# A chain of 64 GRU steps on eight cores: two PSUM banks for the n gate, no 1 - z, and the pick matrix built on GpSimd

## The chip, the cores and the metric

The kernel runs on the eight cores of one Trainium2 chip. Each core works by itself. The time is that of the slowest core, in microseconds on the device; a profile is one execution, and its page shows the core with the longest span.

## The reference, cut to what matters

```
h  = relu(layernorm(x))                        # x: 64 graphs of 128 nodes with 128 features
# layer 0: one weight matrix W [128, 128], carried through the 64 graphs in order
score     = h[t] @ p / |p|;  vals, idx = top_k(score, 128)
x_hat     = h[t][idx] * tanh(vals)             # all 128 rows, sorted by score and scaled
r = sigmoid(x_hat @ Wir.T + bir + W @ Whr.T + bhr)
z = sigmoid(x_hat @ Wiz.T + biz + W @ Whz.T + bhz)
n = tanh(x_hat @ Win.T + bin + r * (W @ Whn.T + bhn))
W = (1 - z) * n + z * W
x[t] += adj[t] @ (h[t] @ W)
# layers 1 to 3 on each graph alone: a recurrence over its nodes, an MLP, a graph convolution
```

Every core computes the whole chain of 64 steps, since W of one graph needs W of the graph before it. Of the graphs themselves a core finishes eight, every eighth one of its chain.

## The kernel before, in words

The engines' programs are written out by hand and meet only in semaphores; an engine runs its own instructions in the order written. In the first stage each engine's program is a `pipeline`: round s issues, for each entry (lag, step) of a list, that step for graph s - lag. So the list sets the order of work within a round, and the lags set by how many rounds a piece runs ahead. The GRU steps have the lag `GRU = 9`, `UN = 4` buffers hold what is computed ahead of them.

Ahead of the GRU, for each graph: `stats_a` and `aggregate_a` (VectorE) take mean and variance, `rstd_a` (GpSimd, for two graphs at a time) the power -0.5, `mean_rstd_a` (VectorE) the bias mean x rstd, `relu_a` (ScalarE) writes h_a, `score_a` (VectorE) the scores, `spread` (TensorE) turns the scores into a row for all partitions in PSUM, `rank` (VectorE) counts for each node the greater scores, `tanh_score` (ScalarE) writes th, `picks` (VectorE, a tensor_scalar with two scalars per partition) builds the matrix pick that holds th where the column is the node's rank, `pick_rows` (TensorE) multiplies it with h_a, and `copy_xa` (ScalarE) brings the product xa to SBUF.

A GRU step: r_s is a sigmoid (ScalarE) of bank 0, which sums the product of xa, that of zw_s (z x W of the last step, `gru_kept`) and that of m_s ((1 - z) x n of the last step, `gru_state`); so r does not wait for W itself, which is m_s + zw_s. `gate_n` (hn_s) and `gate_n2` (pre_s) on VectorE read bank 2, n_s is a tanh (ScalarE), z_s a sigmoid of bank 1, `omz_s` its 1 - z on ScalarE, zw_s = z_s x w_s is made on GpSimd (`gate_z`), m_s = omz_s x n_s and w_s = m_s + zw_s on VectorE. All are 128 x 128 in float32; a float32 matmul stands in the trace as two records.

Beside it run, in some rounds: on own graphs (every eighth) the product with the adjacency (`pick_rows`), `turn_w`, `layer0`, `x1`, `stats_b`, `turn_h`, `copy_ht`; and preparations of layer 1 and 3 (`prep_chains` and `chain_copies` for each of two lanes, row sums, scaled adjacencies, masks on GpSimd). Layers 1 to 3 follow the chain and are the same in both kernels.

## Time and profile before

| what | us |
|---|---|
| median of 3 runs (lowest, highest) | 294.45 (294.45, 295.93) |
| the profiled execution's own time | 294.31 |
| its span on the slowest core, core 6 | 292.4 |
| spans of the eight cores | 281.3 to 292.4 |
| first and last of the 64 r gates on core 6 start at | 16.9 and 178.1 |
| TensorE, VectorE, ScalarE, GpSimd busy over the span | 273.0, 218.4, 212.3, 94.8 |

How to read it: the profiled execution is 0.14 us from the median and its time is its span plus 1.9 us. Busy times are shares of the whole span, over stages with different limits. The 64 r gates mark the first stage; what follows them is left alone by the change.

### The profile page before, as it was taken

What the parts mean: (1) busy time and instruction counts of PE and PEld (TensorE: products, weight loads), DVE (VectorE), ACT (ScalarE), POOL (GpSimd) and SP (SyncE); (2) the same over time, 40 slices, a digit from 0 to 9 for tenths busy, and PEclk for the clock granted to TensorE, in tenths of its full rate; (3) what the DMA queues carried; (4) which work ended last, traced back from release to release, by engine and by line L of the source; (5) the groups of instructions that cost most, each with busy time, mean ns of one, the idle gap of its engine ahead of it and who ended that gap; (6) DMA issues with size and microseconds to landing.
All of it is one profiled execution on the core that took longest, in us unless ns stands there. A gap on an engine that the chain in (4) does not pass through costs nothing. (4 is left out here: it accounts for less than half of the span.)

```text
span 292.4 us, 8122 instructions; the slowest of 8 cores (281.3 to 292.4 us)
## 1 busy us (share of the span) xinstructions
PE 273.0 (93%) x2097; PEld 255.5 (87%) x2097; DVE 218.4 (75%) x1061; ACT 212.3 (73%) x807; POOL 94.8 (32%) x209
## 2 busy tenths in 40 slices
PE   5899999999999999999999996799899899897994
PEld 5699998999899999999999995799799799796883
DVE  2579999999898898898999874255555555567595
ACT  1569898998899999999999784455564355452873
POOL 3337343436537444443444121100000000041682
PEclk9999999999999999999999999599999999997999
...
GB/s 133 225 212 197 1 3 1 82 25 16 64 3 1 2 3 2 2 2 1 3 2 2 0 2 2 0 2 0 8 17 0 3 21 0 11 13 2 2 2 80
DMA packets 18911, 8.45 MB, mean 29 GB/s; under 512 B 4373, under 2 KB 18856, under 8 KB 18856
## 3 DMA queue, kind: packets, MB, share of 16 engines
...
q10 hardware_dynamic: 964, 0.46, 0.6%
q8 instruction: 22, 0.36, 0.5%
...
## 5 line engine op out<-in xcount | busy, mean ns | idle before, releaser
L1181 PE MATMUL bank<-xa_s,w_t 128*128 128x128 f32 x384 | 69.1, 287 | 0.7 <-DVE pre_s L900 0.3
L1181 PEld LDWEIGHTS bank<-xa_s,w_t 128*128 128x128 f32 x384 | 58.0, 201 | 2.3 <-DVE pre_s L900 1.1
L507 POOL TENSOR_TENSOR zw_s<-z_s,w_s 128x128 f32<-128x128 f32 x64 | 29.2, 457 | 69.6 <-ACT z_s L618 69.4
L1181 PE MATMUL bank<-w_s,w_t 128*128 128x128 f32 x258 | 44.3, 295 | 0.0
L1181 PEld LDWEIGHTS bank<-w_s,w_t 128*128 128x128 f32 x258 | 34.3, 194 | 1.4 <-DVE w_s L914 0.2
L632 ACT ACTIVATE h_a<-x_res,rs_a 128x128 f32<-128x128 f32 x64 | 30.8, 483 | 5.2 <-DVE rs_a L867 5.2
L743 ACT ACTIVATE r<-bank 128x128 f32<-128x128 f32 x40 | 11.1, 277 | 32.3 <-PE bank L1181 32.3
L894 DVE SCALAR_TENSOR_TENSOR hn_s<-bank,bcol,r_s 128x128 f32<-128x128 f32 x64 | 22.3, 349 | 12.5 <-ACT r_s L609 8.0
L535 POOL TENSOR_TENSOR x_res<-x_res,h_own 128x256 f32<-128x256 f32 x4 | 3.0, 777 | 75.7 <-DMA h_own<-h_rows 75.7
L1181 PE MATMUL bank<-m_s,w_t 128*128 128x128 f32 x126 | 26.9, 296 | 0.0
L468 POOL TENSOR_TENSOR rs_a<-rs_a,mhalf 128x2 f32<-128x2 f32 x32 | 25.6, 798 | 2.5
L1224 PE MATMUL bank<-pick,h_a 128*128 128x128 f32 x128 | 25.2, 280 | 0.0
L1181 PE MATMUL bank<-zw_s,w_t 128*128 128x128 f32 x126 | 24.9, 280 | 0.0
L618 ACT ACTIVATE z_s<-bank,z_bias 128x128 f32<-128x128 f32 x64 | 23.6, 368 | 1.3 <-PE bank L1181 0.9
L1185 PE MATMUL bank<-ident,gate_in 128*128 128x128 f32 x120 | 23.1, 277 | 0.7 <-ACT gate_in L700 0.7
L880 DVE SCALAR_TENSOR_TENSOR junk<-bank,score,below 128x128 f32<-128x128 f32 x64 | 22.1, 346 | 1.5 <-PE bank L1216 1.4
L900 DVE SCALAR_TENSOR_TENSOR pre_s<-bank,bcol,hn_s 128x128 f32<-128x128 f32 x64 | 22.4, 350 | 1.0
L609 ACT ACTIVATE r_s<-bank 128x128 f32<-128x128 f32 x64 | 17.8, 279 | 7.2 <-PE bank L1181 6.2
L852 DVE BATCH_NORM_STATS2 st_a<-x_res 128x6 f32<-128x128 f32 x64 | 18.4, 289 | 5.9 <-DMA x_res<-in_x_dram 5.9
L626 ACT ACTIVATE n_s<-pre_s 128x128 f32<-128x128 f32 x64 | 19.7, 308 | 3.1 <-DVE pre_s L900 1.7
L889 DVE TENSOR_SCALAR pick<-iota,cnt,th 128x128 f32<-128x128 f32 x64 | 21.8, 340 | 0.0
L621 ACT ACTIVATE omz_s<-z_s 128x128 f32<-128x128 f32 x64 | 19.8, 310 | 2.0
...
## 6 DMA issues: line engine op xcount, KB each, us to landing
...
```

The costliest lines, as they stand in the source:

```text
L468: g_.tensor_tensor(rs_a[:, both, 1:2], rs_a[:, both, 0:1], mhalf[:, 0:2].rearrange("p (a b) -> p a b", b=1), ALU.pow).then_inc(rsA, 1)
L507: g_.tensor_tensor(zw_s[:, :], z_s[:, :], w_s[:, t % 2, :], ALU.mult).then_inc(zo_done, 1)
L618: a.activation(z_s[:, :], bZ[:, 0:P], ACT.Sigmoid, bias=z_bias[:, t:t + 1]).then_inc(z_done, 1)
L621: a.activation(omz_s[:, :], z_s[:, :], ACT.Copy, scale=-1.0, bias=1.0).then_inc(omz_done, 1)
L632: a.activation(h_a[:, u, :], x_res[:, t, :], ACT.Relu, bias=rs_a[:, u, 2:3], scale=rs_a[:, u, 1:2]).then_inc(hA, 1)
L880: v.scalar_tensor_tensor(out=junk[:, 1, u, :], in0=bSB[:, 0:P], scalar=score[:, u, :], in1=below[:, :], op0=ALU.subtract, op1=ALU.is_gt, a ...
L889: v.tensor_scalar(pick[:, u, :], iota[:, :], cnt[:, u, :], th[:, u, :], ALU.is_equal, ALU.mult).then_inc(pick_done, 1)
L894: v.scalar_tensor_tensor(out=hn_s[:, :], in0=bN[:, P:2 * P], scalar=bcol[:, 5:6], in1=r_s[:, :], op0=ALU.add, op1=ALU.mult).then_inc(hn_do ...
L900: v.scalar_tensor_tensor(out=pre_s[:, :], in0=bN[:, 0:P], scalar=bcol[:, 2:3], in1=hn_s[:, :], op0=ALU.add, op1=ALU.add).then_inc(pre_done, 1)
L1181: return mm(out_, l, r, start=start, stop=True, skip_group_check=True)
L1185: return mm(out_, in_, ident[:, :], start=start, stop=True, is_transpose=True, skip_group_check=True)
L1224: ins = mm(bXA[:, 0:P], h_a[:, u, :], pick[:, u, :], start=True, stop=True)
```

## The change

It does seven things. The n gate's two products go to banks 2 and 7 in turn, so the one for the next step may be written while this step's is read; the layer-0 output moves from bank 7 into a free quarter of bank 6. `spread` stands ahead of the next r gate's products on TensorE. 1 - z is no longer made: m_s becomes (z - 1) x n, W = zw_s - m_s, and the r gate's product with m_s takes a negated copy of its weights. `mean_rstd_a` moves from between hn_s and pre_s to behind w_s and the scores. The tanh of the scores is taken for two graphs at once. The copies of the two lanes' chain products are one copy of 256 columns. And `picks` moves from VectorE to GpSimd, one round later, behind zw_s; the GRU's lag becomes 10 and UN becomes 6.

```
-UN = 4
+UN = 6
-        GRU = 9
+        GRU = 10
+        bN = (bN0, bN1)
...
+            def picks(t):                                       # now in the GpSimd program
+
+                u = t % UN
+                pool.wait_ge(rk, t + 1)
+                pool.wait_ge(th_done, t // 2 + 1)
+                need(pool, xa_ps, t - UN + 1)
+                g_.tensor_scalar(pick[:, u, :], iota[:, :], cnt[:, u, :], th[:, u, :], ALU.is_equal, ALU.mult).then_inc(pick_done, 1)
...
-            pipeline(T, [(GRU, gate_z), (GRU + 5, own(rstd_b)),
+            pipeline(T, [(GRU, gate_z), (7, picks), (GRU + 5, own(rstd_b)),
                          (1, second(rstd_a)), (3, pool_norm), (0, clear_links),
...
+                a.activation(whr_neg[:, :], w_t[:, W_HH, :], ACT.Copy, scale=-1.0).then_inc(s_neg, 1)
...
                 a.activation(z_s[:, :], bZ[:, 0:P], ACT.Sigmoid, bias=z_bias[:, t:t + 1]).then_inc(z_done, 1)
-                act.wait_ge(z_done, t + 1)
-                need(act, m_done, t)
-                a.activation(omz_s[:, :], z_s[:, :], ACT.Copy, scale=-1.0, bias=1.0).then_inc(omz_done, 1)
...
-                a.activation(th[:, t % UN, :], score[:, t % UN, :], ACT.Tanh, scale=rpn[:, 0:1]).then_inc(th_done, 1)
+                a.activation(th[:, both, :], score[:, both, :], ACT.Tanh, scale=rpn[:, 0:1]).then_inc(th_done, 1)
...
-                        a.activation(power[:, lane, hop % 2, :], src, ACT.Copy).then_inc(s_pow[lane], 1)
+                    a.activation(flat(power[:, hop % 2, :, :]), src, ACT.Copy).then_inc(s_pow, 1)
...
-                v.tensor_tensor(m_s[:, :], omz_s[:, :], n_s[:, :], ALU.mult).then_inc(m_done, 1)
+                v.scalar_tensor_tensor(out=m_s[:, :], in0=z_s[:, :], scalar=1.0, in1=n_s[:, :], op0=ALU.subtract,
+                                       op1=ALU.mult).then_inc(m_done, 1)
...
-                v.tensor_tensor(w_s[:, (t + 1) % 2, :], m_s[:, :], zw_s[:, :], ALU.add).then_inc(w_ready, 1)
+                v.tensor_tensor(w_s[:, (t + 1) % 2, :], zw_s[:, :], m_s[:, :], ALU.subtract).then_inc(w_ready, 1)
...
-            pipeline(ROUNDS, [(GRU, chain(gate_n)), (2, chain(second(mean_rstd_a))), (GRU + 6, own(mean_rstd_b)), (GRU, chain(gate_n2)), (6, chain(rank)), (0, chain(stats_a)),
+            pipeline(ROUNDS, [(GRU, chain(gate_n)), (GRU, chain(gate_n2)), (6, chain(rank)), (0, chain(stats_a)),
                              (GRU, chain(new_m)), (1, chain(aggregate_a)), (GRU, chain(new_w)),
-                             (6, chain(picks)), (5, chain(score_a)),
+                             (5, chain(score_a)), (2, chain(second(mean_rstd_a))), (GRU + 6, own(mean_rstd_b)),
...
-                need(pe, pre_done, t)
-                add(bN[:, 0:P], w_t[:, W_IH + 2, :], xa_s[:, t % XN, 0, :], True).then_inc(n_gi, 1)
+                add(bN[t % 2][:, 0:P], w_t[:, W_IH + 2, :], xa_s[:, t % XN, 0, :], True)
...
-                    add(bR[:, 0:P], w_t[:, W_HH, :], m_s[:, :]).then_inc(r_ps, 1)
+                    add(bR[:, 0:P], whr_neg[:, :], m_s[:, :]).then_inc(r_ps, 1)
...
-            pipeline(ROUNDS, [(GRU, chain(gru_state)), (GRU, chain(gru_state_w)), (GRU - 1, chain(gru_in_r)), (6, chain(spread)),
-                             (7, chain(pick_rows)), (1, prep_chains), (GRU - 1, chain(gru_in_z)), (GRU - 1, chain(gru_in_n)),
+            pipeline(ROUNDS, [(GRU, chain(gru_state)), (GRU, chain(gru_state_w)), (6, chain(spread)), (GRU - 1, chain(gru_in_r)), (GRU - 1, chain(gru_in_n)),
+                             (8, chain(pick_rows)), (1, prep_chains), (GRU - 1, chain(gru_in_z)),
```

TensorE's order in a round in the middle of the stage, from the products with w_s on. Bank 0 is the r gate, 1 the z gate, 2 and 7 the n gate, 4 the spread scores, 5 xa, 3 the preparations. Before:

```order
L1181 MATMUL bank2<-w_s,w_t 128x128
L1181 MATMUL bank1<-w_s,w_t 128x128
L1185 MATMUL bank0<-ident,br_bc 128x128
L1181 MATMUL bank0<-xa_s,w_t 128x128
L1216 MATMUL bank4<-ident,score 128x128
L1224 MATMUL bank5<-pick,h_a 128x128
L1320 MATMUL bank3<-power,flag_t 128x128 x2
L1181 MATMUL bank1<-xa_s,w_t 128x128
L1181 MATMUL bank2<-xa_s,w_t 128x128
L1273 MATMUL bank6<-ident,w_s 128x128
```

And of the change:

```order
L1183 MATMUL bank2<-w_s,w_t 128x128
L1183 MATMUL bank1<-w_s,w_t 128x128
L1218 MATMUL bank4<-ident,score 128x128
L1187 MATMUL bank0<-ident,br_bc 128x128
L1183 MATMUL bank0<-xa_s,w_t 128x128
L1183 MATMUL bank7<-xa_s,w_t 128x128
L1226 MATMUL bank5<-pick,h_a 128x128
L1325 MATMUL bank3<-power,flag_t 128x128 x2
L1183 MATMUL bank1<-xa_s,w_t 128x128
L1277 MATMUL bank6<-ident,w_s 128x128
```

The spread (bank 4) moved ahead of the product with br_bc, which waits for r_s; the n gate's input product moved up and goes to another bank than the one just read. (The last row of both is work of an own graph, `turn_w`.)

VectorE's order from hn_s of one step to the scores, before:

```order
L894 SCALAR_TENSOR_TENSOR hn_s<-bank,bcol,r_s 128x128
L867 SCALAR_TENSOR_TENSOR rs_a<-mv_a,rs_a 128x2
L900 SCALAR_TENSOR_TENSOR pre_s<-bank,bcol,hn_s 128x128
L880 SCALAR_TENSOR_TENSOR junk,cnt<-bank,score,below 128x128
L852 BN_STATS st_a<-x_res 128x6
L907 TENSOR_TENSOR m_s<-omz_s,n_s 128x128
L860 BN_AGGR mv_a<-st_a 128x2
L914 TENSOR_TENSOR w_s<-m_s,zw_s 128x128
L889 TENSOR_SCALAR pick<-iota,cnt,th 128x128
```

And of the change:

```order
L895 SCALAR_TENSOR_TENSOR hn_s<-bank,bcol,r_s 128x128
L901 SCALAR_TENSOR_TENSOR pre_s<-bank,bcol,hn_s 128x128
L889 SCALAR_TENSOR_TENSOR junk,cnt<-bank,score,below 128x128
L861 BN_STATS st_a<-x_res 128x6
L908 SCALAR_TENSOR_TENSOR m_s<-z_s,n_s 128x128
L869 BN_AGGR mv_a<-st_a 128x2
L916 TENSOR_TENSOR w_s<-zw_s,m_s 128x128
L882 SCALAR_TENSOR_TENSOR junk,score<-h_a,p_bc 128x128
L876 SCALAR_TENSOR_TENSOR rs_a<-mv_a,rs_a 128x2
```

The row between hn_s and pre_s is now the last, and the pick matrix is gone. It stands on GpSimd, whose order over two rounds was:

```order
L507 TENSOR_TENSOR zw_s<-z_s,w_s 128x128 x2
L465 TENSOR_TENSOR rs_a<-mv_a,epsc 128x2
L468 TENSOR_TENSOR rs_a<-rs_a,mhalf 128x2
```

and is:

```order
L509 TENSOR_TENSOR zw_s<-z_s,w_s 128x128
L517 TENSOR_SCALAR pick<-iota,cnt,th 128x128
L509 TENSOR_TENSOR zw_s<-z_s,w_s 128x128
L517 TENSOR_SCALAR pick<-iota,cnt,th 128x128
L467 TENSOR_TENSOR rs_a<-mv_a,epsc 128x2
L470 TENSOR_TENSOR rs_a<-rs_a,mhalf 128x2
```

Each zw_s is followed directly by the pick matrix of a graph three ahead, which no longer waits for anything of its own round.

## Rows read from the trace of the kernel before

**Rows 1.** Instructions of r_s: count, shortest, median and longest ns, first and last start.

```profile
L609 ACT ACTIVATE r_s<-bank x64: 266/277/295, 16.9 to 178.1; 128x128 f32<-128x128 f32 x64
```

**Rows 2.** Timeline of one step: start us, duration us, engine, line, operation.

```profile
55.24 0.28 ACT L609 ACTIVATE r_s<-bank 128x128 f32<-128x128 f32 x1
...
55.62 0.35 DVE L894 SCALAR_TENSOR_TENSOR hn_s<-bank,bcol,r_s 128x128 f32<-128x128 f32 x1 [0.17 <-PE bank L1181]
...
55.79 0.37 ACT L618 ACTIVATE z_s<-bank,z_bias 128x128 f32<-128x128 f32 x1
...
56.00 0.35 DVE L900 SCALAR_TENSOR_TENSOR pre_s<-bank,bcol,hn_s 128x128 f32<-128x128 f32 x1
...
56.23 0.46 POOL L507 TENSOR_TENSOR zw_s<-z_s,w_s 128x128 f32<-128x128 f32 x1 [2.12 <-ACT z_s L618]
...
56.40 0.30 ACT L626 ACTIVATE n_s<-pre_s 128x128 f32<-128x128 f32 x1
...
56.74 0.28 DVE L907 TENSOR_TENSOR m_s<-omz_s,n_s 128x128 f32<-128x128 f32 x1
...
57.17 0.39 PE L1181 MATMUL bank<-m_s,w_t 128*128 128x128 f32 x2
...
57.60 0.28 ACT L609 ACTIVATE r_s<-bank 128x128 f32<-128x128 f32 x1
```

**Rows 3.** Timeline of an own graph's step with layer0 (L1278) on TensorE.

```profile
122.99 0.28 DVE L907 TENSOR_TENSOR m_s<-omz_s,n_s 128x128 f32<-128x128 f32 x1
...
123.14 0.39 PE L1278 MATMUL bank<-wn_s,xa_s 128*128 128x128 f32 x2
...
123.59 0.39 PE L1181 MATMUL bank<-m_s,w_t 128*128 128x128 f32 x2
```

**Rows 4.** Timeline, ScalarE busy when the product with m_s is done.

```profile
95.28 0.45 PE L1181 MATMUL bank<-m_s,w_t 128*128 128x128 f32 x2
...
96.17 0.28 ACT L609 ACTIVATE r_s<-bank 128x128 f32<-128x128 f32 x1
```

**Rows 5.** Timeline of VectorE: mean x rstd between hn_s and pre_s.

```profile
98.92 0.35 DVE L894 SCALAR_TENSOR_TENSOR hn_s<-bank,bcol,r_s 128x128 f32<-128x128 f32 x1 [0.17 <-PE bank L1181]
...
99.32 0.23 DVE L867 SCALAR_TENSOR_TENSOR rs_a<-mv_a,rs_a 128x2 f32<-128x2 f32 x1
...
99.48 0.34 DVE L900 SCALAR_TENSOR_TENSOR pre_s<-bank,bcol,hn_s 128x128 f32<-128x128 f32 x1
```

**Rows 6.** Timeline of VectorE: a preparation, issued just ahead of hn_s.

```profile
50.08 0.69 DVE L969 TENSOR_TENSOR low_s<-adj_s,dinv_bc 128x512 f32<-128x512 f32 x1
```

**Rows 7.** Timeline, where GpSimd and VectorE work at the same time.

```profile
28.53 0.45 POOL L507 TENSOR_TENSOR zw_s<-z_s,w_s 128x128 f32<-128x128 f32 x1
...
28.78 0.36 DVE L907 TENSOR_TENSOR m_s<-omz_s,n_s 128x128 f32<-128x128 f32 x1
...
63.46 0.46 POOL L507 TENSOR_TENSOR zw_s<-z_s,w_s 128x128 f32<-128x128 f32 x1
...
63.87 0.30 POOL L525 TENSOR_SCALAR_AFFINE_SELECT low_s<-low_s 128x128 f32<-128x128 f32 x1
...
69.87 0.35 POOL L525 TENSOR_SCALAR_AFFINE_SELECT low_s<-low_s 128x128 f32<-128x128 f32 x1
69.98 0.38 DVE L873 SCALAR_TENSOR_TENSOR junk<-h_a,p_bc 128x128 f32<-128x128 f32 x1
```

**Rows 8.** Groups of GpSimd by shape: count, busy us, mean ns, idle us and its enders.

```profile
L468 POOL TENSOR_TENSOR rs_a<-rs_a,mhalf 128x2 f32<-128x2 f32 x32 | 25.6, 798 | 2.5
...
L465 POOL TENSOR_TENSOR rs_a<-mv_a,epsc 128x2 f32<-128x2 f32 x32 | 6.8, 212 | 28.2 <-DVE mv_a L860 14.9 <-ACT h_a L632 13.4
...
L456 POOL CAST ident_b<-ident 128x128 bf16<-128x128 f32 x1 | 0.3, 289 | 0.1
```

**Rows 9.** Timeline of VectorE: ranks of two following rounds before the first GRU step.

```profile
13.37 0.35 DVE L880 SCALAR_TENSOR_TENSOR junk<-bank,score,below 128x128 f32<-128x128 f32 x1 [0.20 <-PE bank L1216]
...
15.17 0.35 DVE L880 SCALAR_TENSOR_TENSOR junk<-bank,score,below 128x128 f32<-128x128 f32 x1 [0.32 <-PE bank L1216]
```

More of the change, by code:

```diff
@@ L82, in graph_layers @@
         w_t = sb("w_t", [P, 13, P])
+        whr_neg = sb("whr_neg", [P, P])
         w1 = sb("w1", [P, 2, P])
@@ L144, in graph_layers @@
         hn_s, pre_s, zw_s = sb("hn_s", [P, P]), sb("pre_s", [P, P]), sb("zw_s", [P, P])
-        omz_s, m_s = sb("omz_s", [P, P]), sb("m_s", [P, P])
+        m_s = sb("m_s", [P, P])
         wn_s = sb("wn_s", [P, 2, P])
@@ L183, in graph_layers @@
         s_flag = sem("flags_ready")
-        s_pow_ps, s_pow = [sem(f"power_product{i}") for i in range(2)], [sem(f"power_copied{i}") for i in range(2)]
+        s_pow_ps, s_pow = sem("power_products"), sem("powers_copied")
         s_cnt_ps, s_more, s_last = sem("chains_counted"), sem("more_ready"), sem("last_rows_ready")
@@ L893, in gate_n @@
                 dve.wait_ge(r_done, t + 1)
-                v.scalar_tensor_tensor(out=hn_s[:, :], in0=bN[:, P:2 * P], scalar=bcol[:, 5:6], in1=r_s[:, :],
+                v.scalar_tensor_tensor(out=hn_s[:, :], in0=bN[t % 2][:, P:2 * P], scalar=bcol[:, 5:6], in1=r_s[:, :],
                                        op0=ALU.add, op1=ALU.mult).then_inc(hn_done, 1)
@@ L899, in gate_n2 @@
                 need(dve, n_done, t)
-                v.scalar_tensor_tensor(out=pre_s[:, :], in0=bN[:, 0:P], scalar=bcol[:, 2:3], in1=hn_s[:, :],
+                v.scalar_tensor_tensor(out=pre_s[:, :], in0=bN[t % 2][:, 0:P], scalar=bcol[:, 2:3], in1=hn_s[:, :],
                                        op0=ALU.add, op1=ALU.add).then_inc(pre_done, 1)
@@ L973, in link_flags @@
             def link_flags(t):
-                for lane in range(2):
-                    m, hop = chain_hop(t, lane)
-                    if hop == 0:
+                m, hop = chain_hop(t)
+                if hop == 0:
+                    for lane in both_lanes:
                         dve.wait_ge(s_masked, LANES * m + lane + 1)
-                        need(dve, s_pow_ps[lane], HOPS * m)
+                        need(dve, s_pow_ps, HOPS * m)
                         v.tensor_scalar(link_flag[:, lane, :], link(lane, m, m), 0.0, None, ALU.not_equal).then_inc(s_flag, 1)
@@ L1305, in prep_chains @@
             def prep_chains(t):
[L1307 to L1313 removed]
+                m, hop = chain_hop(t)
+                if m is None:
+                    return
+                need(pe, s_pow, HOPS * m + hop)
+                if hop == 0:
+                    pe.wait_ge(s_flag, LANES * (m + 1))
+                    pe.wait_ge(s_wt_sb, 10)
+                for lane in both_lanes:
+                    cols = bPrep[:, lane * P:(lane + 1) * P]
                     if hop == 0:
[L1315 to L1316 removed]
                         ins = mm(cols, link_flag[:, lane, :], ident_b[:, :], start=True, stop=True)
                     else:
[L1319 removed]
+                        right = link_flag[:, lane, :] if hop == 1 else power[:, (hop - 1) % 2, lane, :]
                         ins = mm(cols, flag_t[:, lane, :], right, start=True, stop=True)
[L1321 removed]
+                ins.then_inc(s_pow_ps, 1)
             def count_chains(t):
                 if t == COUNT_AT:
[L1325 to L1329 removed]
+                    pe.wait_ge(s_pow, HOPS * NBK)
+                    mm(bPrep[0:1, 0:len(MORE_SWEEPS) * NBK], ones[:, :], found[:, :, :].rearrange("p a m -> p (a m)"),
+                       start=True, stop=True).then_inc(s_cnt_ps, 1)
             def gate_input(m, lane, i, cols, start=True):
```

92 lines of the change are left out of this document (37 added, 55 removed).

## The prediction, made before the changed kernel had run

> **What bounds the kernel now.** I read, in this order, the page, the list of r_s, one step's timeline, then the periods from r_s to r_s. The 64 r gates start from 16.9 to 178.1 us [rows 1]: 63 periods take 161.2 us. The change touches only these and what lies ahead of them; the 114 us behind the last r gate stay.
>
> A step without extra work shows the bound [rows 2]. From r_s at 55.24 each instruction waits for the one before: hn_s 55.62, pre_s 56.00, n_s 56.40, m_s 56.74 (ends 57.02), the product with m_s 57.17, r_s again at 57.60. The period is 2.366 us by the nanoseconds, and no engine shortens it: it is the floor, 63 x 2.366 = 149.1. What is above it, 12.2 us, is the most that this stage can give back. By what was late in each period I sort it so: the product with m_s waits for TensorE's queue, 4.5 us in 21 periods; r_s waits for ScalarE, 2.1 in 21; hn_s waits for VectorE, 3.1 in 13; pre_s is held behind mean x rstd, 1.4 in 13; the rest, mostly the first step, 1.1.
>
> **Part by part.** *TensorE.* Layer0's two records stand ahead of the product with m_s, which ends 0.71 us after m_s where the floor has 0.54 (122.99 + 0.28 = 123.27 against 123.59 + 0.39 = 123.98; 57.02 against 57.56) [rows 2, 3]. A record takes 0.11 of TensorE's queue: 123.14 to 123.59 holds four [rows 3]. The spread leaves this stretch for the gap in which TensorE waits for r_s, so each of some 20 such periods loses 0.11: 2.2 us less. The second n bank only takes a wait away that is rarely last: nothing. The rest of the 4.5 (fold products in two rounds, and 0.06 to 0.16 a period) stays: 2.3.
>
> *ScalarE.* The product ended at 95.73 and r_s started at 96.17 [rows 4], the worst of 21. Per step 1 - z goes, every other step a tanh, and two copies become one. Cover is then ample: 2.1 us less. One copy of weights at the start is added, beside other start work.
>
> *VectorE.* pre_s starts 0.38 after hn_s at the floor and 0.56 with mean x rstd between (99.48 less 98.92) [rows 2, 5]. Moved behind the scores it lies in the wait for r_s: 1.4 less. `picks` leaves; instructions of its size last 0.28 to 0.36 and overlap a little with the next [rows 2, 7], so I count 0.25 of queue. Where a preparation such as low_s, 0.69 long, makes hn_s late [rows 6], it now makes it 0.25 less late, or not at all: over the 13 periods 1.9 of 3.1. One wait of VectorE for a mask from GpSimd is the largest part of what stays; the mask is not later than before, since GpSimd idled there for h_a (13.4 us in all) [rows 8], which six buffers end, and the pick fits into that. m_s by another form with the same two inputs costs the same. Of the rest, 0.9 goes, since the rank of the first step no longer waits for a spread behind other products.
>
> Sum without the pick's own cost: 2.2 + 2.1 + 1.4 + 1.9 + 0.9 = 8.5 us.
>
> *One round more ahead of the first step.* Two following rounds there lie 1.80 apart (13.37 to 15.17) [rows 9]. The bounds are 0 and 1.8; the spreads no longer queue behind the GRU's products, so I take the middle: 0.9.
>
> *picks on GpSimd.* This decides. z_s starts 0.55 after r_s, zw_s 0.99 [rows 2]. The instruction queued behind zw_s starts 0.41 after it (63.46, 63.87) [rows 7]: the pick matrix starts 1.40 after r_s. m_s starts at 1.50 and would end at 1.78 [rows 2]. Where a GpSimd instruction that reads SBUF is already under way, a VectorE instruction with two SBUF inputs ends 0.15 after it. zw_s ends at 28.98, and the m_s begun inside it at 29.14 after 0.36 us for 0.28; the affine select ends at 70.22, the scores begun 0.11 into it at 70.36 after 0.38 [rows 7]. On all cores I found it so in each overlap where VectorE came 0.02 us or more behind; where it came first, GpSimd waited. So with a pick of d us, m_s ends at 1.40 + d + 0.15, later by d - 0.23, and everything behind follows, z_s too, so that it repeats each step.
>
> The Trainium skill (SBUF — State Buffer, "Who interferes with whom") states a rule that speaks against this place for the pick: a VectorE instruction with two SBUF inputs and a GpSimd instruction that reads SBUF exclude each other, and the later one is blocked for the whole of the other. The trace agrees that it is held, with 0.15 where the letter of the rule would have m_s take its whole 0.28 behind the pick; by the letter m_s would be late by d - 0.10, the pick would cost 11.9 and the time would be 298.6. The rows decide, and I go on with 0.15.
>
> d is not in the trace. Nearest below are one-input instructions of the same 128 columns: the affine select 0.30 [rows 7] and the cast 0.29 [rows 8]; above, two inputs, 0.46 [rows 2]. The pick has one tensor input, two operations and two scalars per partition, so I take it nearer the lower end, 0.33: m_s later by 0.10. It counts in 57 periods (six, over 2.75 us, have another thing late): 5.7 us, less 1.2 that the 20 own-graph periods would have lost on TensorE anyway: 4.5. Ends: 0.29 gives 3.4 - 1.2 = 2.2, 0.46 gives 13.1 - 1.2 = 11.9.
>
> **Sum.** -8.5 + 0.9 + 4.5 = -3.1 us on the profiled execution's 294.31, which is 0.14 from the median of the runs, 294.45. Forecast: 291.2 us.
>
> **Rivals.**
> - *The pick is dearer* (slower). The same mechanism, d at or above 0.42. At 0.42 m_s is 0.19 later: 10.8 - 1.2 = 9.6, and the sum is +2.0; at 0.46 it is +4.3 (298.7). It turns from gain to loss at d = 0.38. For it: two operations and two scalars, and GpSimd's 0.46 for two inputs. Against it: the affine select compares and selects in 0.30.
> - *m_s gets through first, or the pick starts later.* Then only the pick waits, and the sum is -8.5 + 0.9 = -7.6 (286.7). For it: m_s is only 0.10 behind. Against it: the scores were held at 0.11, and cores show holds from 0.02 on.
> - *It comes out even.* d between 0.36 and 0.41, the gain of 8.5 given back almost whole: 293 to 296.
> - *m_s is held for its whole length.* Late by d - 0.10, 0.23 at d = 0.33: 13.1 - 1.2 = 11.9, 298.6 us. Against it: two overlaps of two kinds end 0.14 to 0.16 behind GpSimd [rows 7], so it gets 0.02, which also holds what a two-scalar instruction may add. It is what the skill's page above would give by its letter.
> - *GpSimd becomes late.* In rounds with masks or clears, zw_s (0.46), pick (0.33), rstd (0.2 and 0.8) [rows 8] and a mask (0.3) [rows 7] make 2.1 of a period of 2.4 to 2.5; two masks, or one clear, pass it in some five rounds, by about 0.2: +1 us, on top of any of these and counted in their chances.
>
> **How the numbers follow.** The likeliest case, d about 0.30 to 0.36, has 0.41 (289.5 to 293). Nothing held: 0.08. Even: 0.21. Dearer: 0.28. Held whole: 0.02. A measurement of this kernel tells about 0.5% (1.5 us) from no change. Faster takes the first two, 0.49; same 0.21; slower 0.30. The range runs from 288.0, which leaves out the unheld case, to 298.5, the price of two inputs; the likeliest case's own range is 289.5 to 293.
>
> **What would show it.** The period of a quiet step is 2.47 instead of 2.37, m_s lasts 0.38 instead of 0.28 and ends 0.15 behind the pick; the pick's row reads 0.33. pre_s is 0.38 behind hn_s in every step. The product with m_s ends 0.54 behind it in layer0's steps. r_s starts 0.04 behind that product in every step. The first r gate starts at 17.8, the last at 175. The forecast is wrong if the pick costs over 0.38, if it is not held against m_s at all, or if the fill costs 2 us.

## The result, and the profile after

The changed kernel takes 298.69 us (297.91 to 299.65) against 295.19 of the kernel before in the same session: a ratio of 1.0119, 95% interval 1.0076 to 1.0162. The 295.19 is the median of four runs of which one, 323.02, was in the chip's slower state; the other three have the median 294.45, and the ratio is that of fast runs. The changed kernel is slower by 1.2%, and 298.69 lies just above the forecast's range (288.0 to 298.5). The profiled execution took 297.91 us, with a span of 296.0 on core 6.

The list of r_s, against [rows 1]:

```profile
L620 ACT ACTIVATE r_s<-bank x64: 255/278/286, 19.1 to 181.3; 128x128 f32<-128x128 f32 x64
```

The first r gate starts 2.2 us later and the 63 periods take 162.2 instead of 161.2 us. What lies behind the last r gate is nearly as long as before, 114.7 against 114.3 us on core 6. The three together are the difference of the two spans on core 6: 2.24 + 0.93 + 0.41 = 3.6 (296.0 against 292.4).

The instructions of the pick matrix (shortest, median, longest ns), then the waits from 30 to 155 us (us in total, times, longest), and GpSimd's in the kernel before:

```profile
L517 POOL TENSOR_SCALAR pick<-iota,cnt,th x64: 792/898/934, 14.6 to 175.6; 128x128 f32<-128x128 f32 x64
```

```profile
POOL zw_s L509 <- ACT z_s L629: 25.5, 31, 1.4
...
PEld bank L1183 <- POOL zw_s L509: 2.7, 6, 0.8
...
PE bank L1183 <- POOL zw_s L509: 1.4, 4, 0.6
```

```profile
POOL zw_s L507 <- ACT z_s L618: 48.0, 41, 2.2
```

The pick was forecast at 0.33 us and lasts 0.87 on average. TensorE now waits for zw_s, 4.1 us in ten waits. Before, GpSimd stood idle for z_s for 48.0 us in this stretch; now it is 25.5.

Two steps of the timeline, with GpSimd's and VectorE's rows only:

```profile
123.88 0.90 POOL L517 TENSOR_SCALAR pick<-iota,cnt,th 128x128 f32<-128x128 f32 x1
...
123.96 0.32 DVE L908 SCALAR_TENSOR_TENSOR m_s<-z_s,n_s 128x128 f32<-128x128 f32 x1
...
126.29 0.81 POOL L517 TENSOR_SCALAR pick<-iota,cnt,th 128x128 f32<-128x128 f32 x1
...
126.48 0.40 DVE L908 SCALAR_TENSOR_TENSOR m_s<-z_s,n_s 128x128 f32<-128x128 f32 x1
```

In both steps m_s begins inside the pick, as the scores did inside the affine select in [rows 7]. But it isn't held to 0.15 behind the pick's end: it ends at 124.28 and 126.88, 0.50 and 0.22 before it. Over all cores, m_s that starts 50 to 150 ns into the pick ends 0.40 behind the pick's start (205 cases), and m_s that starts 150 to 300 ns into it ends 0.585 behind it (174 cases). GpSimd lets it through part of the way.

The hold goes both ways. Ahead of the first GRU step no m_s runs beside a pick, and there each of the 24 picks on the eight cores takes 0.79 to 0.81 us. Where m_s starts 50 to 150 ns into it, the pick takes 0.90 (median); where m_s starts 150 to 300 ns into it, 0.80. So m_s is let in early at the price of a pick that is 0.1 us longer, or it waits to 0.585 and the pick keeps its length. Some 0.06 of the 0.87 is this. One such pick, ahead of the first step:

```profile
17.27 0.81 POOL L517 TENSOR_SCALAR pick<-iota,cnt,th 128x128 f32<-128x128 f32 x1 [0.16 <-ACT th L650]
```

GpSimd in the longest of the periods with a late zw_s:

```profile
70.98 0.46 POOL L509 TENSOR_TENSOR zw_s<-z_s,w_s 128x128 f32<-128x128 f32 x1 [1.10 <-ACT z_s L629]
71.42 0.90 POOL L517 TENSOR_SCALAR pick<-iota,cnt,th 128x128 f32<-128x128 f32 x1
72.30 0.19 POOL L475 TENSOR_TENSOR rs_b<-mv_b,epsc 128x1 f32<-128x1 f32 x1
72.56 0.58 POOL L477 TENSOR_TENSOR rs_b<-rs_b,mhalf 128x1 f32<-128x1 f32 x1
73.11 0.19 POOL L467 TENSOR_TENSOR rs_a<-mv_a,epsc 128x2 f32<-128x2 f32 x1
73.39 0.69 POOL L470 TENSOR_TENSOR rs_a<-rs_a,mhalf 128x2 f32<-128x2 f32 x1
74.03 0.32 POOL L535 TENSOR_SCALAR_AFFINE_SELECT low_s<-low_s 128x128 f32<-128x128 f32 x1
74.32 0.45 POOL L509 TENSOR_TENSOR zw_s<-z_s,w_s 128x128 f32<-128x128 f32 x1
```

From one zw_s to the next, 3.3 us, GpSimd is never idle for more than 0.1. z_s had ended 1.0 us ahead of the second zw_s, m_s (73.92, for 0.28) waits for nobody, and its product waits in TensorE's queue behind that with zw_s: 0.8 us later than elsewhere. Both rstd fall on one round here, and in four more periods; the five hold 3.3 us of the lateness on this core. With the GRU at 9 rounds rstd_b came in the rounds without rstd_a; the tenth round moved it onto them.

**How the periods are sorted.** I sorted each kernel's 63 periods as the prediction does: the floor of 149.1 us, and above it what was late. All numbers are us, the middle of the eight cores in the profiled execution; the number behind a name is that of the experiment below. "Behind" is what follows the last r gate. "Fill" runs from ScalarE's copy of the first state into w_s to the first r gate, so that the arrival of the weights, which moves by a microsecond from core to core, is left out. "PE/zw" is the lateness of the product with m_s in periods in which zw_s itself was over 0.2 us late, "PE" the rest.

```
kernel                 fill   63 periods   PE  PE/zw  ACT  hn_s  pre_s  m_s held  behind
before                 3.59     161.05    4.43  0.07  2.09 3.09   1.44    0.38    109.0
after                  5.45     162.08    2.17  4.05  1.19 2.15  -0.05    3.74    109.2
picks on vector (1)    5.93     158.97    2.89  0.07  2.24 4.40   0.00    0.53    109.0
pick, one op. (2)      5.26     161.20    1.41  1.62  1.17 2.16  -0.02    6.09    109.4
pick, immediates (3)   5.28     159.59    2.60  1.55  1.66 2.11  -0.04    2.83    108.9
rstd_b apart (4)       5.45     160.00    2.42  0.75  2.04 2.42  -0.05    3.57    111.3
all else (5)           4.27     158.32    3.25  0.07  1.92 4.03  -0.15    0.48    109.3
spread behind (6)      3.99     159.91    3.77  0.07  2.54 4.03  -0.18    0.40    109.0
GRU at 10 (12)         5.93     159.15    3.37  0.07  2.23 4.30  -0.13    0.59    109.1
no 1 - z alone (7)     3.66     161.64    4.38  0.07  2.05 3.60   1.40    0.51    109.6
before + pool pick (8) 3.76     168.50    2.61  0.35  2.58 2.35  10.07    1.34    107.7
mean x rstd back (9)   5.45     168.33    2.11  0.07  1.88 2.43  10.57    2.43    109.2
n in PSUM (11)         5.45     158.98    2.83  3.67  1.92 2.16  -0.03   -0.16    109.1
pick behind rstd (10)  5.80     176.99    1.64 18.75  2.64 2.73  -0.02    2.34    111.1
spread split (13)      3.80     158.30    3.13  0.07  1.92 4.03  -0.14    0.54    109.4
masks earlier (13)     3.81     159.12    2.79  1.83  1.89 3.44  -0.14    0.55    109.7
GpSimd mended (14)     5.66     156.59    3.15  0.56  2.35 2.26  -0.05   -0.17    111.8
last graph early (14)  5.66     156.98    3.32  0.50  2.37 2.27  -0.04   -0.15    109.4
```

### The profile page after: what moved, and what is told of

Same layout as the page of the kernel before. It is cut to its first block and busy times, and to the rows that moved or that the text cites. A ratio compares the mean times of both kernels' runs of the same rounds, so it can differ in the third digit from the quotient of the medians.

```text
span 296.0 us, 7769 instructions; the slowest of 8 cores (284.9 to 296.0 us)
## 1 busy us (share of the span) xinstructions
PE 272.4 (92%) x2095; PEld 254.4 (86%) x2095; DVE 207.8 (70%) x997; ACT 186.9 (63%) x668; POOL 146.7 (50%) x273
## 3 DMA queue, kind: packets, MB, share of 16 engines
q1 hardware_dynamic: 17892, 7.35, 10.1%
HBM read 6.37 MB, written 1.05 MB: 25 GB/s over the span
## 5 line engine op out<-in xcount | busy, mean ns | idle before, releaser
L1183 PE MATMUL bank<-xa_s,w_t 128*128 128x128 f32 x384 | 66.4, 283 | 0.0
L517 POOL TENSOR_SCALAR pick<-iota,cnt,th 128x128 f32<-128x128 f32 x64 | 55.4, 865 | 3.4 <-ACT th L650 3.4
L1183 PEld LDWEIGHTS bank<-xa_s,w_t 128*128 128x128 f32 x384 | 54.9, 197 | 0.3 <-ACT xa_s L658 0.2
L1183 PE MATMUL bank<-m_s,whr_neg 128*128 128x128 f32 x126 | 28.0, 304 | 1.1 <-DVE m_s L908 0.5
L1183 PE MATMUL bank<-zw_s,w_t 128*128 128x128 f32 x126 | 26.6, 293 | 2.1 <-POOL zw_s L509 1.9
L470 POOL TENSOR_TENSOR rs_a<-rs_a,mhalf 128x2 f32<-128x2 f32 x32 | 23.4, 732 | 2.5
L908 DVE SCALAR_TENSOR_TENSOR m_s<-z_s,n_s 128x128 f32<-128x128 f32 x64 | 21.4, 334 | 2.3 <-ACT n_s L634 1.5
L1183 PEld LDWEIGHTS bank<-m_s,whr_neg 128*128 128x128 f32 x126 | 18.8, 189 | 4.8 <-DVE m_s L908 3.8
```

The source lines that it names most:

```text
L470: g_.tensor_tensor(rs_a[:, both, 1:2], rs_a[:, both, 0:1], mhalf[:, 0:2].rearrange("p (a b) -> p a b", b=1), ALU.pow).then_inc(rsA, 1)
L517: g_.tensor_scalar(pick[:, u, :], iota[:, :], cnt[:, u, :], th[:, u, :], ALU.is_equal, ALU.mult).then_inc(pick_done, 1)
L908: v.scalar_tensor_tensor(out=m_s[:, :], in0=z_s[:, :], scalar=1.0, in1=n_s[:, :], op0=ALU.subtract, op1=ALU.mult).then_inc(m_done, 1)
L1183: return mm(out_, l, r, start=start, stop=True, skip_group_check=True)
```

## The experiments

**1. Picks on VectorE again, all else of the change kept.**

```diff
             # GpSimd
-            pipeline(T, [(GRU, gate_z), (7, picks), (GRU + 5, own(rstd_b)),
+            pipeline(T, [(GRU, gate_z), (GRU + 5, own(rstd_b)),
             # VectorE, behind (GRU, chain(new_w))
-                             (5, chain(score_a)), (2, chain(second(mean_rstd_a))), (GRU + 6, own(mean_rstd_b)),
+                             (7, chain(picks)), (5, chain(score_a)), (2, chain(second(mean_rstd_a))), (GRU + 6, own(mean_rstd_b)),
```

> The changed kernel with the pick matrix built on VectorE again, behind new_w, one round later than before the change (the tanh comes in pairs); all other edits and the longer fill stay. Theory A (GpSimd): the pick of 0.87 us costs the changed kernel 3.7 us of held m_s in 38 steps and 3.6 us in seven periods in which zw_s waits for GpSimd; both go, and about 1.3 us come back for the longer queue of VectorE. The 63 periods take about 156 us instead of 162.2, the first r gate stays at 19, and the time is about 292.5 us, 0.985 to 0.995 of before. Theory B (the other edits cost the time, the pick is only where it shows): the 63 periods stay at 161 to 162 and the time is within 1 us of the changed kernel's 298.7.

Measured: 295.81 us, 1.0006 of before (0.9980 to 1.0031); 63 periods of 159.0 us. Theory A holds in kind, at half the expected size: the pick on GpSimd costs 3.1 us of periods net. Gross it costs 3.2 (m_s held) and 4.0 (late zw_s); given back are 2.25 on hn_s, 1.05 on ScalarE and 0.7 on TensorE (the changed kernel against this run, line by line of the table). The forecast had the net nearly right (4.5 - 1.9 = 2.6) by terms that were wrong.

**2. The pick with the compare alone.** The product with the tanh is left out.

```diff
-                g_.tensor_scalar(pick[:, u, :], iota[:, :], cnt[:, u, :], th[:, u, :], ALU.is_equal, ALU.mult).then_inc(pick_done, 1)
+                g_.tensor_scalar(pick[:, u, :], iota[:, :], cnt[:, u, :], None, ALU.is_equal).then_inc(pick_done, 1)
```

> The changed kernel with the pick matrix built by one operation, the compare alone, with one scalar per partition; the multiplication by the tanh is left out, so the output is another. It sizes the instruction. Theory P (each operation is a pass of its own over the 128 columns): the pick takes about 0.45 us instead of 0.87, zw_s is late in the rounds with rstd_b by some 0.3 instead of 0.7 us, m_s is held to 0.15 behind the pick as forecast or less, and the time falls by 3 to 5 us, to about 294.5. Theory S (a fixed cost for an instruction with scalars from SBUF): the pick takes 0.6 to 0.85 us and the time falls by less than 2 us.

Measured: 297.59 us, 1.0068 (1.0039 to 1.0097).

```profile
L517 POOL TENSOR_SCALAR pick<-iota,cnt x64: 597/612/794, 15.8 to 176.4; 128x128 f32<-128x128 f32 x64
```

0.61, so theory S by the duration. The lateness of zw_s falls from 4.1 to 1.6 us, but m_s is held longer, 6.1 instead of 3.7: it now ends 0.51 behind the pick's start, where many ended at 0.40. A shorter instruction on GpSimd held VectorE more. The traces show the other side of it: where m_s starts 70 to 130 ns into this pick, it isn't let in before 0.51 and the pick keeps its 0.60 us, where the full pick lets it in at 0.40 and is 0.1 us longer for it.

**3. The two operations with constants in the instruction.** The rank and the tanh are left out.

```diff
-                g_.tensor_scalar(pick[:, u, :], iota[:, :], cnt[:, u, :], th[:, u, :], ALU.is_equal, ALU.mult).then_inc(pick_done, 1)
+                g_.tensor_scalar(pick[:, u, :], iota[:, :], 3.0, 0.5, ALU.is_equal, ALU.mult).then_inc(pick_done, 1)
```

> The changed kernel with the pick matrix built on GpSimd by the same two operations with two constants in the instruction instead of two scalars per partition, so the output is another. It sizes the scalars. With one operation and one scalar the instruction took 0.61 us, with two and two 0.87. If each operation costs its 0.26, it takes about 0.8 to 0.87 here; if each scalar from SBUF costs its 0.26, it takes about 0.35, the price of the affine select; in between, both cost.

Measured: 295.83 us in one run; the pick takes

```profile
L517 POOL TENSOR_SCALAR pick<-iota x64: 637/646/812, 15.1 to 173.4; 128x128 f32<-128x128 f32 x64
```

Both cost. Against the 0.80 of a pick with no m_s beside it, the two scalars from SBUF cost 0.15, and what stays, 0.65 with two operations, is twice the affine select of [rows 7]. One operation and one scalar fewer save 0.19 (0.61).

**4. rstd_b one round later.**

```diff
-(GRU + 5, own(rstd_b)) ... (GRU + 6, own(mean_rstd_b)) ... (GRU + 7, own(relu_b))
+(GRU + 6, own(rstd_b)) ... (GRU + 7, own(mean_rstd_b)) ... (GRU + 8, own(relu_b))
```

> The changed kernel with rstd_b, mean x rstd of b and relu_b each one round later, so that GpSimd has rstd_b in the rounds without rstd_a, as before the change. Theory A: five periods of 2.9 to 3.2 us (after steps 21, 29, 37, 45, 53), where zw_s comes 0.7 to 1.0 us late because pick, rstd_b, rstd_a and zw_s together need more than one period, become ordinary ones of 2.5: about 3 us less, 295.5 us. Rival: GpSimd is only late in another round (zw_s 0.46, pick 0.87, rstd_b 0.8 make 2.1 of 2.5 there, so it should not be); then the periods only move and the time stays at 298 to 299.

Measured: 297.37 us, 1.0067 (1.0035 to 1.0099); the periods take 160.0 us, 2.1 less than after, and zw_s's share falls from 4.05 to 0.75. The meeting of the two rstd was the cause. But the time gained only 1.3 us, because the part behind the last r gate grew by 2.0 (run 14 says why).

**5. All else: picks on VectorE, one tanh per graph, the GRU at 9 rounds.** What stays is the two n banks, spread first, no 1 - z, the moved mean x rstd, merged copies and six buffers.

```diff
-        GRU = 10
+        GRU = 9
...
+                             (6, chain(picks)), (5, chain(score_a)), (2, chain(second(mean_rstd_a))), (GRU + 6, own(mean_rstd_b)),
...
-(6, chain(second(tanh_score))), ... (8, chain(copy_xa)), ... (8, chain(pick_rows))
+(6, chain(tanh_score)), ... (7, chain(copy_xa)), ... (7, chain(pick_rows))
```

> The changed kernel with the picks on VectorE at the round they had before, tanh of each graph alone, and so the GRU at 9 rounds as before: what is left of the change is the two n banks, spread first, the m_s without 1 - z, mean x rstd behind w, the merged copies and six buffers. Theory A: first r gate at 16.9 to 17.3, the 63 periods at about 156.5 (PE 2.7, ScalarE 1.5, VectorE 2.5 to 3, nothing for m_s and pre_s above the floor of 149.1), the time about 289.5 us, 0.975 to 0.985 of before. Theory B (the other edits gain nothing, since TensorE and VectorE only wait elsewhere): 294 to 296 us.

Measured: 293.64 us, 0.9938 (0.9913 to 0.9963). Faster than before by 0.6%, less than half of what I expected here. The periods gain 2.7 us, where the forecast had 6.6 for these edits, and the fill loses 0.7.

**6. The same with spread behind the r gate's input product.**

```diff
-(6, chain(spread)), (GRU - 1, chain(gru_in_r)),
+(GRU - 1, chain(gru_in_r)), (6, chain(spread)),
```

> The kernel of the run with all else (picks on VectorE, GRU at 9 rounds, one tanh per graph) with one edit taken back: spread stands behind the r gate's input product again. Theory F: in the fill the spread of the next graph waits for its score while the products of xa stand behind it, so the first r gate comes about 1 us later with spread first; taken back, it starts at 17.3 to 17.6 instead of 18.5 (middle of the cores), and the 63 periods take 1 to 1.5 us more (TensorE late by 4.4 instead of 3.3). The time is then within 0.5 us of that run, at 0.994 of before. Rival: the 1.1 us of fill come from the copy of negated weights on ScalarE; then the first r gate stays at 18.5 and the time is 1 to 1.5 us above that run. Rival: spread first gains nothing in the GRU, and the time falls by 1 us.

Measured: 295.13 us, 0.9989 (0.9969 to 1.0008). Spread first gains 1.6 us of periods and costs 0.28 of fill. The gain lies behind the first period, 1.1 us on TensorE and 0.6 on ScalarE. The first period gains nothing: m_s comes 0.5 earlier there, and its product with the r gate's weights 0.6 later in TensorE's queue, which is in the column PE of the table.

**7. No 1 - z, alone, in the kernel before.**

```diff
-                a.activation(omz_s[:, :], z_s[:, :], ACT.Copy, scale=-1.0, bias=1.0).then_inc(omz_done, 1)
-                v.tensor_tensor(m_s[:, :], omz_s[:, :], n_s[:, :], ALU.mult).then_inc(m_done, 1)
+                v.scalar_tensor_tensor(out=m_s[:, :], in0=z_s[:, :], scalar=1.0, in1=n_s[:, :], op0=ALU.subtract,
+                                       op1=ALU.mult).then_inc(m_done, 1)
...
```

The negated copy of the weights and w_s = zw_s - m_s come with it, as in the change.

> The kernel before with one edit: no 1 - z, m_s is (z - 1) x n, its product takes negated weights, w_s is zw - m_s. Theory W: the 1 - z lay in the time in which ScalarE waited for pre_s anyway; ScalarE's lateness of 2.1 us comes from relu, h_b, copies and read-outs that are queued between n_s and r_s, and stays at 1.8 to 2.1. The 63 periods shorten by less than 0.7 us (m_s of the first step), the fill grows by 0 to 0.3 for the copy of negated weights, and the time is within 0.3% of before. Rival (the forecast's step): 1 us or more of ScalarE's 2.1 goes, and the time is about 1 us lower, 0.9965.

Measured: 295.30 us, 0.9983 (0.9950 to 1.0016): no change. ScalarE's lateness stays at 2.05 us. Theory W holds. The timeline of ScalarE (and TensorE's product) in the step of [rows 4]:

```profile
94.85 0.31 ACT L625 ACTIVATE n_s<-pre_s 128x128 f32<-128x128 f32 x1 [0.44 <-DVE pre_s L899]
95.07 0.26 ACT L647 ACTIVATE xa_s<-bank 128x128 f32<-128x128 f32 x1
...
95.23 0.48 ACT L631 ACTIVATE h_a<-x_res,rs_a 128x128 f32<-128x128 f32 x1
...
95.58 0.45 PE L1181 MATMUL bank<-m_s,whr_neg 128*128 128x128 f32 x2
...
95.77 0.20 ACT L675 ACTIVATION_READ_ACCUMULATOR power<-bank 128x1 f32 x1
...
96.11 0.49 ACT L684 ACTIVATE h_b<-x_res,rs_b 128x128 f32<-128x128 f32 x1
96.50 0.28 ACT L611 ACTIVATE r_s<-bank 128x128 f32<-128x128 f32 x1
```

Where 1 - z stood, ScalarE is now idle for 0.44 us until pre_s comes. Behind n_s nothing changed: relu, copies, read-outs and h_b run without a gap until r_s, which starts 0.47 behind its product.

**8. Picks on GpSimd, alone, in the kernel before.**

```diff
-                             (6, chain(picks)), (5, chain(score_a)),
+                             (5, chain(score_a)),
...
-            pipeline(T, [(GRU, gate_z), (GRU + 5, own(rstd_b)),
+            pipeline(T, [(GRU, gate_z), (6, picks), (GRU + 5, own(rstd_b)),
```

> The kernel before with one edit: the pick matrix is built on GpSimd, behind zw_s, in the same round as before. Four buffers, one tanh per graph and the GRU at 9 rounds stay, so rstd_b lies in rounds without rstd_a. Theory A (GpSimd): the pick takes 0.87 us; m_s is held by about 3.5 us in all, as in the changed kernel; zw_s is seldom late (about 1 us); VectorE's late hn_s loses about 1.3. The 63 periods take 163 to 165 instead of 161.2 us, and the time is +2 to +4 us, 1.005 to 1.014 of before. Rival (the pick itself is cheap, the changed kernel's loss comes from its fill and from the meeting of rstd_a and rstd_b alone): within 1 us of before.

Measured: 303.40 us, 1.0282 (1.0235 to 1.0328): about 8 us slower, where theory A allowed 4 at most and the rival 1. The new item is pre_s, 10.1 us late. VectorE and GpSimd there:

```profile
70.44 0.19 POOL L465 TENSOR_TENSOR rs_a<-mv_a,epsc 128x2 f32<-128x2 f32 x1
70.72 0.72 POOL L468 TENSOR_TENSOR rs_a<-rs_a,mhalf 128x2 f32<-128x2 f32 x1
...
70.98 0.35 DVE L894 SCALAR_TENSOR_TENSOR hn_s<-bank,bcol,r_s 128x128 f32<-128x128 f32 x1 [0.41 <-ACT r_s L617]
...
71.47 0.23 DVE L875 SCALAR_TENSOR_TENSOR rs_a<-mv_a,rs_a 128x2 f32<-128x2 f32 x1
...
71.62 0.34 DVE L900 SCALAR_TENSOR_TENSOR pre_s<-bank,bcol,hn_s 128x128 f32<-128x128 f32 x1
```

The pick pushes rstd back, mean x rstd waits for it (71.44), and pre_s stands behind mean x rstd: 0.64 behind hn_s instead of 0.38.

**9. Mean x rstd between hn_s and pre_s again, in the changed kernel.**

```diff
-            pipeline(ROUNDS, [(GRU, chain(gate_n)), (GRU, chain(gate_n2)), (6, chain(rank)), (0, chain(stats_a)),
+            pipeline(ROUNDS, [(GRU, chain(gate_n)), (2, chain(second(mean_rstd_a))), (GRU + 6, own(mean_rstd_b)), (GRU, chain(gate_n2)), (6, chain(rank)), (0, chain(stats_a)),
...
-                             (5, chain(score_a)), (2, chain(second(mean_rstd_a))), (GRU + 6, own(mean_rstd_b)),
+                             (5, chain(score_a)),
```

> The changed kernel with one edit taken back: mean x rstd stands between hn_s and pre_s again. Theory M (the edits depend on each other): with the pick in GpSimd's queue, rstd comes 0.9 us later, and mean x rstd between hn_s and pre_s waits for it, as in the run of before with the pick alone on GpSimd, where pre_s came late by 10.1 us in 36 periods. The 63 periods take 5 to 10 us more than the 162.1 of the changed kernel, and the time is 304 to 308 us. Rival (the forecast's price of the move, 1.4 us): 163 to 164, time 299 to 301.

Measured: 304.87 us, 1.0289 (1.0206 to 1.0372); periods 168.3. Theory M holds: with the pick on GpSimd the move is worth 6.2 us of periods.

**10. The pick behind both rstd** (with rstd_b apart, as in run 4).

```diff
-            pipeline(T, [(GRU, gate_z), (7, picks), (GRU + 6, own(rstd_b)),
-                         (1, second(rstd_a)), (3, pool_norm), (0, clear_links),
+            pipeline(T, [(GRU, gate_z), (GRU + 6, own(rstd_b)),
+                         (1, second(rstd_a)), (7, picks), (3, pool_norm), (0, clear_links),
```

> The changed kernel with rstd_b one round later (as in the run before with rstd_b apart) and the pick matrix behind both rstd in GpSimd's queue, instead of between zw_s and them. Theory H (the place of the pick beside m_s and in front of rstd is what costs): in the rounds with rstd the pick starts about 2.3 us behind r_s, so it no longer overlaps m_s there; m_s is held by about 2 instead of 3.6 us, zw_s is late in fewer rounds, and the 63 periods take 158 to 159 us instead of 160.0; the time is 295.5 to 296.5. Rival: the pick then runs into the next zw_s (pick ends 3.2 us behind r_s, z_s ends 0.9 us behind the next), or into the r gate's own product through a late pick matrix, and the periods take 160 or more.

Measured: 315.57 us, 1.0691 (1.0651 to 1.0731). The rival, and far beyond it: zw_s late by 18.8 us in the periods sorted there. A wait between 30 and 155 us, then the timeline of a late zw_s:

```profile
POOL rs_a L467 <- ACT h_a L640: 14.5, 20, 1.0
```

```profile
131.02 0.72 POOL L470 TENSOR_TENSOR rs_a<-rs_a,mhalf 128x2 f32<-128x2 f32 x1
...
131.49 0.37 ACT L629 ACTIVATE z_s<-bank,z_bias 128x128 f32<-128x128 f32 x1
...
131.73 0.81 POOL L517 TENSOR_SCALAR pick<-iota,cnt,th 128x128 f32<-128x128 f32 x1
...
132.51 0.55 POOL L509 TENSOR_TENSOR zw_s<-z_s,w_s 128x128 f32<-128x128 f32 x1
```

rstd first waits for its inputs, 20 times in this stretch, and so zw_s, behind the pick, starts 0.65 after z_s's end. In the changed kernel the pick fills that wait.

**11. n_s in PSUM, in the changed kernel.**

```diff
-a.activation(n_s[:, :], pre_s[:, :], ACT.Tanh)
+a.activation(bN[t % 2][:, 2 * P:3 * P], pre_s[:, :], ACT.Tanh)
...
-v.scalar_tensor_tensor(out=m_s[:, :], in0=z_s[:, :], scalar=1.0, in1=n_s[:, :],
+v.scalar_tensor_tensor(out=m_s[:, :], in0=z_s[:, :], scalar=1.0, in1=bN[t % 2][:, 2 * P:3 * P],
```

> The changed kernel with the tanh of the n gate written into the n bank of PSUM, so that m_s has one input in SBUF and one in PSUM; the values are the same. Theory X (the pick holds an instruction of VectorE only if both of its inputs lie in SBUF): m_s has one length in all steps, 0.28 to 0.36 us, also where it starts 50 to 300 ns behind the pick; w_s, with two inputs in SBUF, is still held. Held time of m_s falls from 3.7 us to nothing, against up to 0.07 us a step for the input in PSUM (pre_s and hn_s, with one such input, take 0.35), so the time stays within 1.5 us of the changed kernel. Rival (it is another wait of m_s): its length keeps varying with its start against the pick, 0.28 to 0.44.

Measured: 295.68 us, 0.9982 (0.9942 to 1.0023), 3.0 us below the changed kernel.

```profile
L908 DVE SCALAR_TENSOR_TENSOR m_s<-z_s,bank x64: 268/272/290, 21.8 to 180.7; 128x128 f32<-128x128 f32 x64
...
L517 POOL TENSOR_SCALAR pick<-iota,cnt,th x64: 786/796/917, 15.5 to 173.7; 128x128 f32<-128x128 f32 x64
```

m_s has one length, also in the 374 cases on all cores in which it starts 50 to 300 ns into a pick. The pick's median falls from 0.90 to 0.80 with it. Theory X holds: only an m_s with both inputs in SBUF is held, and with one in PSUM it doesn't lengthen the pick either. The Trainium skill (SBUF — State Buffer, "Who interferes with whom") states that a VectorE instruction with at most one input in SBUF does not contend with GpSimd, and one with two contends with a GpSimd instruction that reads SBUF; this run agrees with it. The section also calls the shared port pair "an exclusive lock"; that the later one is kept out for the whole of the other isn't what the rows above show, where m_s ends 0.2 to 0.5 us ahead of the pick's end.

**12. All else (run 5) with the GRU at 10 rounds.**

```diff
-        GRU = 9
+        GRU = 10
```

> The kernel of the run with all else with the GRU at 10 rounds instead of 9 and nothing else. It prices the round of the fill alone. Theory R: the first r gate starts 0.6 to 1.0 us later (19.1 to 19.5 instead of 18.5, middle of the cores), and rstd_b meets rstd_a in GpSimd's rounds, which costs nothing while the pick isn't there; the 63 periods stay at 158 to 159, the time is 0.5 to 1.2 us above that run, 0.996 to 0.998 of before. Rival: the round is hidden (no more than 0.2), and the pairs of tanh cost the rest of the fill; or the round costs its 1.8 us whole.

Measured: 296.24 us, 1.0007 (0.9967 to 1.0047), 2.6 us above run 5, more than I expected. The fill grows by 1.66 us: the round costs nearly the whole 1.8 of [rows 9].

**13. Spread first only in the GRU's rounds; then also masks one round earlier.**

```diff
-(6, chain(spread)), (GRU - 1, chain(gru_in_r)),
+(6, chain(spread_in_gru)), (GRU - 1, chain(gru_in_r)), (6, chain(spread_in_fill)),
-        LOW_AT, MASK_AT, CHAIN_AT, EPS_AT, COUNT_AT = 26, 31, 32, 62, 61
+        LOW_AT, MASK_AT, CHAIN_AT, EPS_AT, COUNT_AT = 26, 30, 32, 62, 61
```

> The kernel of the run with all else (picks on VectorE, GRU at 9 rounds) with spread first only in the rounds in which the GRU runs, and behind the r gate's input product in the rounds ahead of it; the negated weights are copied two rounds later. Theory F: the first r gate is at 17.4 to 17.8 as with spread behind, the 63 periods take 158.3 to 158.8 as with spread first, so the time is 0.7 to 1.0 us below that run: 0.990 to 0.992 of before. Rival: the round at the border loses what the fill gains, and the time is that run's, 0.994.

> As the run with spread split, with GpSimd's masks one round earlier (MASK_AT 30 instead of 31), so that the two link flags of the first block don't wait for a mask of the same round. Theory L: the period after step 24 (3.22 us, of which 0.87 us is the wait for the mask) becomes 2.4, and the 63 periods take 0.8 us less, 157.5 to 158.0. Rival: the links arrive too late for it (the first mask waits for a transfer), or the masks of two rounds fall on rounds with rstd, and zw_s is late instead; then nothing is gained.

In both, ScalarE's copy of the negated weights also comes two rounds later.

Measured: 292.58 us, 0.9919 (0.9887 to 0.9950), theory F: the fill is 0.47 us shorter than in run 5 and the periods are the same. How much of that is the spread's and how much the copy's isn't shown. With earlier masks 293.75 us, 0.9940 (0.9918 to 0.9962): the wait of the link flags went, but zw_s was late by 1.8 us instead, the rival.

**14. Three mends in the changed kernel: n in PSUM, rstd_b later, spread split. Then the last graph's rstd_b at its old round.**

> The changed kernel, the pick matrix still on GpSimd, with three mends that the runs before priced one by one: n in PSUM (the 63 periods 3.1 us shorter), rstd_b one round later (2.1 us shorter), spread first only in the rounds in which the GRU runs (0.3 us less ahead of the first r gate). Theory: they add up, since the first is a hold of m_s, the second a late zw_s and the third lies ahead of the first step: the 63 periods take 156.9 us, the first r gate stays some 5.2 us behind the copy of the first state, and the time is 5 to 5.5 us below the changed kernel's, 0.993 to 0.995 of before. Rival: they overlap (a shorter step leaves GpSimd's queue less room, and zw_s is late again); then the periods take 158 to 159 and the time is 0.998 to 1.0 of before.

Measured: 294.67 us, 0.9972 (0.9937 to 1.0007). The periods add up as expected, 156.6, but behind the last r gate it is 111.8 us instead of 109.2.

```diff
-(GRU + 6, own(rstd_b))
+(GRU + 6, but_last(rstd_b)), (GRU + 5, last(rstd_b))
```

> The kernel of the mended run, with rstd_b, mean x rstd of b and relu_b of the last graph at the rounds that they had in the changed kernel; only the seven others are one round later. In the mended run the 63 periods took 156.6 us as expected, but what lies behind the last r gate took 111.8 us instead of 109.2 (middle of the cores). Theory Q: the last graph's h_b waits for its round there and the layer behind the GRU waits for it, so this edit gives 2.0 to 2.6 us back with the periods unchanged: about 292.3 us, 0.988 to 0.991 of before. Rival: the longer stretch comes from something else (the r gates end earlier and the tail starts at the same time anyway, set by a transfer or by the link chains); then the time stays at 0.997.

(mean_rstd_b and relu_b alike.) Measured: 293.53 us, 0.9897 (0.9858 to 0.9935), with 109.4 us behind the last r gate: theory Q. This version, pick on GpSimd, and that of run 13, pick on VectorE, both beat both kernels, and their intervals overlap.

## Why the prediction was wrong

It forecast -3.1 us and +3.5 was measured. The steps that failed are ScalarE's 2.1 us, of which 0.2 came in run 5; the price of the pick on GpSimd, in its length and in its hold; the zw_s that comes late behind it, 4.0 us that the sum put at nothing; and the fill, at half of its size. By its own steps:

- **TensorE, -2.2: right in the main.** Without the pick on GpSimd the lateness fell from 4.4 to 3.3 (run 5), and 0.6 of the 3.3 is new and lies in the first period. Behind the first period 1.8 is gone. The spread leaving the stretch ahead of m_s's product is 1.1 of it, and 0.6 more on ScalarE (run 6).
- **ScalarE, -2.1: wrong.** 1.9 stays with the merged copies (run 5); with the GRU at 10 it is 2.24 with the tanh in pairs (run 1) and 2.23 without (run 12); and 1 - z alone changes nothing (run 7). I took busy time off an engine and called it cover. 1 - z stood ahead of n_s, in a wait. By the timeline of run 7 what makes r_s late is what is queued between n_s and r_s: the relus h_a and h_b, the copy of power with its read-out; no run moves them. This is the largest of the missing gains.
- **Mean x rstd, -1.4: right for pre_s, but only half the story.** pre_s is on time (1.44 to -0.15), but hn_s is 0.9 later (3.09 to 4.03 in run 5). Behind the scores mean x rstd stands ahead of the preparations, which would do it; but run 7, which leaves it in its place, already has 0.5 of the 0.9 (3.60), and no run moves it alone, so its share stays open. And I priced it apart from the pick. Beside the pick it is worth 6.2 us (run 9).
- **Picks leaving VectorE, -1.9: right**, 2.25 by run 1.
- **The rest, -0.9: not as reasoned.** What is above the floor and in no column of the table went from 0.45 to -0.38 (run 5), 0.8 less, which is near the number. But it was to come out of the first period, and that takes 2.53 to 3.02 us on the eight cores before, 2.46 to 3.47 in run 5 and 2.40 to 3.42 in the changed kernel: no gain shows there.
- **The fill, +0.9: mis-sized.** 1.86 was measured: 1.66 for the round (run 12), 0.68 for the other edits (run 5; 0.28 of it is spread first, run 6), less 0.5, since the pick is off VectorE's queue (run 1). I chose the middle between 0 and 1.8 because "the spreads no longer queue"; spread first delays there.
- **The pick on GpSimd, +4.5: both factors wrong, in opposite directions.** It takes 0.87, not 0.33, and 0.80 even where nothing holds it; by my formula m_s would end 0.64 us late in 57 periods, 36 us. But m_s isn't held to the end of a long pick: 3.2 us in some 40 periods. The rule of 0.15 was read off instructions of 0.30 to 0.46 us and doesn't reach to one of 0.9. The 298.6 of the rival "held for its whole length" is near the measured time by accident; its mechanism wasn't seen. The same holds for "the pick is dearer".
- **GpSimd becomes late, +1 as a rival and nothing in the sum: the right mechanism, four times too small.** 4.0 us. With 0.33 it would have passed the period by 0.2 in a few rounds. I also didn't see from the order that the tenth round puts rstd_b onto the rounds of rstd_a (run 4).

The rule of 0.15 for what GpSimd holds did not fit each overlap of the trace before either, as I wrote it did. There w_s, with two inputs in SBUF, starts 0.20 to 0.37 us into the power of rs_b, 0.56 to 0.64 us long with one column, in 48 cases on the eight cores. It keeps its 0.29 us and mostly ends ahead of GpSimd:

```profile
130.77 0.62 POOL L475 TENSOR_TENSOR rs_b<-rs_b,mhalf 128x1 f32<-128x1 f32 x1
...
131.02 0.29 DVE L914 TENSOR_TENSOR w_s<-m_s,zw_s 128x128 f32<-128x128 f32 x1
```

The sum of what was seen, in the middle of the cores: -2.7 of periods for the other edits (run 5), +0.8 for the GRU at 10 (run 12, periods) and -0.2 for the tanh in pairs (run 1 against 12), +3.1 for the pick on GpSimd (run 1), and +1.9 of fill: +2.9. The two medians differ by 3.5, the interval of the ratio being 2.2 to 4.8 us. On core 6, which sets the time, the two profiled spans differ by 3.6; the rest of it are the weights, which came 0.4 us later there, and the 0.4 behind the last r gate.

Open is what in a long GpSimd instruction lets VectorE through at 0.40 or at 0.585 us, and why with one operation fewer it isn't let in before 0.51.
